# Batch 1's hit sum, second normalisation, transpose and routing put at other places in the engines' streams

### What does this kernel compute?

```
def _L0_xattn_ref(h, adj_raw, Wq, Wk, gamma_raw):
    ...
    topk_vals = jax.lax.top_k(sim, k)[0]          # k = 76 of 256
    threshold = topk_vals[:, :, -1:]
    sparse_mask = (sim >= threshold).astype(sim.dtype)
    A_learned = jax.nn.sigmoid(sim) * sparse_mask
    A_learned = (A_learned + jnp.swapaxes(A_learned, -1, -2)) * 0.5
    gamma = jax.nn.sigmoid(gamma_raw)
    return (1.0 - gamma) * adj_raw + gamma * A_learned

def _L0_ffn_ref(x, gate_w, w1, w2, w3, ws1, ws2, ws3):
    xf = x.reshape(-1, DIM)
    scores = jax.nn.softmax(xf @ gate_w.T, axis=-1)
    weights, idx = jax.lax.top_k(scores, K)       # K = 2 of E = 8
    h = jnp.einsum('td,eid->eti', xf, w1)
    g = jax.nn.silu(h) * jnp.einsum('td,eid->eti', xf, w3)
    eo = jnp.einsum('eti,edi->etd', g, w2)
    comb = jnp.einsum('tke,tk->te', jax.nn.one_hot(idx, E, dtype=xf.dtype), weights)
    y = jnp.einsum('etd,te->td', eo, comb)
    z = jax.nn.silu(xf @ ws1.T) * (xf @ ws3.T) @ ws2.T
    return (y + z).reshape(shape)

x = x + _L0_xattn_ref(ctx_512, _layernorm(x, axis=-1), ...)
x = x + _L0_ffn_ref(_layernorm(x, axis=-1), ...)
```

### What does the change do?

On TensorE, `sum_hits(1)` goes from ahead of `up(0, 1)` to behind it, and `transpose_z(1)` from behind `up(0, 4)` to inside it, ahead of its last quarter. The scaling of batch 1's z goes from ScalarE to VectorE (`norm2_first` becomes `normed2(b)`, called for batches 0 and 1), and GpSimd leaves out two small operations for it. In VectorE's stream, `gate_values(0, 0)` goes ahead of `lower_up(3, 0)`, the load of batch 1's hit sum ahead of its `select`, `residual1(1)` ahead of `gate_values(0, 2)`, and `route_b(0)` from ahead of `low_g(0, 0)` to behind `gate_values(0, 4)`.

```diff
--- before.py
+++ after.py
@@ -435,7 +435,7 @@
             def norm2(b):
                 pool.wait_ge(stats2_ready, b + 1)
                 link(nc.gpsimd.tensor_scalar(var2[:, :], mv2[:, :, 1], 1e-5, None, ALU.add))
-                if b == 0:
+                if b <= 1:
                     nc.gpsimd.tensor_tensor(rs2[:, :], var2[:, :], minus_half[:, :], ALU.pow).then_inc(rs2_ready, 1)
                 else:
                     link(nc.gpsimd.tensor_tensor(rs2[:, :], var2[:, :], minus_half[:, :], ALU.pow))
@@ -766,7 +766,6 @@
             second_balance(2)
             tanh_logits(0)
             silu(0, 3)
-            normed2(1)
             last_pivot(2)
             silu(0, 4)
             high_z(1)
@@ -996,7 +995,7 @@
                     dve.wait_ge(dve_self, near_mark[t])
                     last = pick_kth(t)
                 last.then_inc(kth_ready, 1)
-                if b >= 1:
+                if b >= 2:
                     load_hits(b)
                 dve.wait_ge(kth_ready, b + 1)
                 dve.wait_ge(sig_ready, b + 1)
@@ -1056,12 +1055,12 @@
                 dve.wait_ge(x1_ready, b + 1)
                 stats(x1[b % 3], st2, mv2, stats2_ready)
 
-            def norm2_first():
-
-                dve.wait_ge(rs2_ready, 1)
-                dve.wait_ge(stats2_ready, 1)
-                for t in range(T):
-                    nc.vector.tensor_scalar(z[:, t, :], x1[0][:, t, :], mv2[:, t, 0:1], rs2[:, t:t + 1],
+            def normed2(b):
+
+                dve.wait_ge(rs2_ready, b + 1)
+                dve.wait_ge(stats2_ready, b + 1)
+                for t in range(T):
+                    nc.vector.tensor_scalar(z[:, t, :], x1[b % 3][:, t, :], mv2[:, t, 0:1], rs2[:, t:t + 1],
                                             ALU.subtract, ALU.mult).then_inc(z_ready, 1)
 
             def low_z(b):
@@ -1188,7 +1187,7 @@
             add_masked0()
             residual1(0)
             score_stats(2)
-            norm2_first()
+            normed2(0)
             lower_up(1, 0)
             count_above(1)
             low_z(0)
@@ -1196,22 +1195,24 @@
             drop_above(1)
             take_near(1, 0)
             take_near(1, 1)
+            gate_values(0, 0)
             lower_up(3, 0)
-            gate_values(0, 0)
+            read_hits(1)
             lower_up(3, 1)
-            read_hits(1)
+            load_hits(1)
             select(1)
+            gate_values(0, 1)
             norm1(2)
-            gate_values(0, 1)
+            residual1(1)
             gate_values(0, 2)
-            residual1(1)
             route_a(0)
-            route_b(0)
+            normed2(1)
+            gate_values(0, 3)
             low_g(0, 0)
             score_stats(3)
-            gate_values(0, 3)
             low_z(1)
             gate_values(0, 4)
+            route_b(0)
             count_above(2)
             gate_values(1, 0)
             drop_above(2)
@@ -1397,6 +1398,8 @@
                     return
                 for a, (bank, ready) in enumerate(((ps_h, h_ready), (ps_u, u_ready))):
                     for n, e in enumerate(experts_of(s)):
+                        if (b, s) == (0, SLOTS - 1) and (a, n) == (1, 1):
+                            transpose_z(1)
                         dst = bank[i % 2][:, n * N:(n + 1) * N]
                         m = 0
                         for w, zz in ((up_hi, z_hi), (up_lo, z_hi), (up_hi, z_lo)):
@@ -1476,14 +1479,13 @@
             transpose_z(0)
             keep_warm(2)
             up(0, 0)
+            up(0, 1)
             sum_hits(1)
-            up(0, 1)
             up(0, 2)
             transpose_masked(1)
             logits(0)
             up(0, 3)
             up(0, 4)
-            transpose_z(1)
             down(0, 0)
             up(1, 0)
             up(1, 1)
```

### What did one profiled run look like?

The page is one execution under the profiler, slowest core; times in us unless marked ns, Lnnn a source line. Parts: engine busy times, 40 slices in busy tenths (PEclk is TensorE's granted clock), DMA queues, the critical chain, the costliest instruction groups (busy, mean ns, idle before and its releaser), DMA issues.

```text
span 111.3 us, 2540 instructions
## 1 busy us (share of the span) xinstructions
PE 104.8 (94%) x834; PEld 101.7 (91%) x834; DVE 85.3 (77%) x276; ACT 61.2 (55%) x155; POOL 71.0 (64%) x141
## 2 busy tenths in 40 slices
PE   6999599798999999999999999999999999999990
PEld 6778499787999989999999999999999999999990
DVE  6677989899899969989649989962998877283241
ACT  4159998999797779922499054135425060154100
POOL 4036888769999799868899837663091550645700
PEclk9999999999999999999999999999999999999999
DMA  1699995000000074000005502002900037420002
GB/s 43 159 338 358 306 381 185 3 0 0 0 3 6 3 174 203 0 9 0 0 3 171 215 0 94 0 3 77 297 12 3 0 103 197 180 94 0 0 6 94
DMA packets 8159, 10.35 MB, mean 93 GB/s; under 512 B 1936, under 2 KB 6544, under 8 KB 8144
## 3 DMA queue, kind: packets, MB, share of 16 engines
q1 hardware_dynamic: 7776, 10.13, 28.5%
q10 hardware_dynamic: 368, 0.04, 0.3%
HBM read 9.09 MB, written 1.08 MB: 91 GB/s over the span
## 4 chain that ended last, share of the span: by engine, by line
PE 79%; POOL 12%; DVE 4%; issue 3%; POOLq 0%; DVEq 0%
PE ps_h L1411 23%; PE ps_u L1411 22%; PE ps_y L1439 20%; PE ps_a L1439 3%; PE ps_c L1358 3%; PE ps_u L1284 2%; POOL up_lo L353 2%; PE ps_b L1341 1%; PE ps_a L1329 1%; PE ps_h L1293 1%; PE ps_c L1300 1%; POOL rs L373 1%; DVE st L872 1%; POOL not_over L422 1%; POOL dev L407 1%
## 5 line engine op out<-in xcount | busy, mean ns | idle before, releaser
L454 POOL TENSOR_TENSOR gc<-prod,weights 128x512 f32<-128x512 f32 x16 | 26.8, 1686 | 18.0 <-DMA weights<-gates 9.0
L701 ACT ACTIVATE sil<-ps_h 128x512 f32<-128x512 f32 (+1 forms) x20 | 10.7, 546 | 14.3 <-PE ps_h L1411 14.3
L1439 PE MATMUL ps_y<-dn_hi,g_hi 128*128 128x256 f32 x63 | 18.0, 286 | 0.0
L1439 PE MATMUL ps_y<-dn_hi,g_lo 128*128 128x256 f32 x63 | 17.7, 281 | 0.0
L1439 PE MATMUL ps_y<-dn_lo,g_hi 128*128 128x256 f32 x63 | 17.7, 281 | 0.0
L712 ACT ACTIVATE g_hi<-gc 128x512 fp32r<-128x512 f32 x16 | 9.7, 629 | 12.4 <-POOL gc L454 12.4
L1140 DVE TENSOR_TENSOR g_lo<-gc,g_hi 128x512 fp32r<-128x512 f32 x16 | 13.0, 831 | 3.6 <-ACT g_hi L712 3.5
L1411 PE MATMUL ps_h<-z_hi,up_hi 128*128 128x256 f32 x70 | 14.6, 290 | 0.0
L1411 PE MATMUL ps_h<-z_lo,up_hi 128*128 128x256 f32 x70 | 14.1, 283 | 0.0
L1411 PE MATMUL ps_u<-z_hi,up_hi 128*128 128x256 f32 x70 | 14.0, 282 | 0.0
L1284 PE MATMUL ps_u<-ones 128*128 128x128 f32 x90 | 13.1, 297 | 1.0 <-POOL ones L459 1.0
(11 more groups left out here) (210 smaller groups left out, 252.1 us busy)
## 6 DMA issues: line engine op xcount, KB each, us to landing
weights<-gates SPq DMA_DIRECT2D x8, 512.0 KB, 4.5
x_sb<-in_x SPq DMA_DIRECT2D x4, 256.0 KB, 6.1
up_raw<-in_w1t SPq DMA_DIRECT2D x4, 256.0 KB, 5.8
up_raw<-in_w3t SPq DMA_DIRECT2D x4, 256.0 KB, 6.0
dn_raw<-in_w2t SPq DMA_DIRECT2D x4, 256.0 KB, 6.3
out_x<-fin SPq DMA_DIRECT2D x3, 256.0 KB, 2.1
out_x<-fin SPq DMA_DIRECT2D x2, 128.0 KB, 1.7
ctx_sb<-in_ctxT SPq DMA_DIRECT2D x1, 192.0 KB, 3.8
```

The lines of the kernel that those rows point to most:

```text
L454: nc.gpsimd.tensor_tensor(gc[k % 2][:, :].rearrange("p (n t q) -> p n t q", n=2, t=T), prod[s][:, :].rearrange("p (n t q) -> p n t q", n=2 ...
L701: nc.scalar.activation(sil[i % 2][:, :w], ps_h[i % 2][:, :w], ACT.Silu).then_inc(silu_ready, 1)
L1439: last = nc.tensor.matmul(dst[:, t * D:(t + 1) * D], g[s][:, tok], w[:, e, :], start=(s == 0 and first and m == 0), stop=(s == SLOTS - 1 a ...
```

### How long did it take before?

| what | value |
|---|---|
| time, median of 3 runs (lowest to highest) | 113.32 us (113.22 to 113.59) |
| the profiled execution's own time, its span | 113.09 us, 111.3 us |
| TensorE busy (share of the span) | 104.8 us (94%) |
| VectorE, GpSimd, ScalarE busy | 85.3 us (77%), 71.0 us (64%), 61.2 us (55%) |
| TensorE in the chain that ended last | 79% |
| TensorE busy from 26 to 38 us, and from 41 to 100 us | 12.00 of 12.00 us, and 59.00 of 59.00 us |
| granted clock, every stretch | 1.00 |

### What was expected?

TensorE, hardly idle from 26 us, was taken to bound the kernel; its lead of about 1 us is spent waiting for z of batch 2, so 113.3 + 1.7 gives 115.0 us, 8 times in 10 between 113.9 and 115.9 us.

### Did it help?

New time over old: 1.0286, so slower.

| what | before | after |
|---|---|---|
| time, median of 6 runs each (lowest to highest) | 113.27 us (112.43 to 113.59) | 116.22 us (115.95 to 117.11) |
| ratio, 95% interval | 1 | 1.0286 (1.0234 to 1.0338) |
| the profiled execution's own time, its span | 113.09 us, 111.3 us | 116.04 us, 114.2 us |
| mean granted TensorE clock of the span | 1.00 | 0.985 |

What follows compares the result with a forecast made beforehand.

Steps and rivals of the forecast that it cites:

- Late weights: Routing of batch 0 behind slot 4's product: combine weights at about 41.3 us, where they came at 37.10 us.
- The lead of TensorE: Hit sum of batch 1 (0.52 us) and low-half wait (about 0.5 us) go: TensorE about 1 us ahead at 41 us.
- the end slips with it: At the transpose of z of batch 2: late z delays TensorE and the end by 1.7 us; earlier lead spent waiting.
- the 1.7 us or more of the forecast: GpSimd's first two gates end at 50.0 us or later, so batch 2's residual, begun at 48.26 us, slips this much.
- The forecast path: Late gates delay batch 2's residual, then GpSimd's norms and ScalarE's z without a gap, then TensorE's transpose: 1.7 us.

Runs made afterwards that it cites:

- the run made to measure it: The changed kernel with 10 matmuls of ones ahead of the transpose of mask 2: 115.74 us, median of four; ratio 1.0202 to the kernel before.

### Why was the prediction right in direction and too low in size?

The prediction was 115.0 us, from 113.9 to 115.9 us; the kernel took 116.22 us.

- **Main cause.** The routing of batch 0 was moved behind the product of slot 4, so GpSimd's first two gates (its products with the routing weights, 3.18 us together) began at 46.46 us in place of 43.65 us and ran beside VectorE's two masks of batch 2. Each mask reads two tensors from SBUF, started while a gate ran, and was held by it: the two took 3.07 us in place of 0.88 us. TensorE waited 2.76 us for them. With that move alone undone the kernel took 113.46 us against 113.13 us before; with the gates as late but cut to 0.49 us, in one run, 112.99 us. With the gates held back until the masks were written the masks took 0.88 us again, though the time was 117.05 us, as VectorE's next product then waited 1.81 us for a gate.
- **Late weights: close.** Weights ready at about 41.3 us, back from memory at 46.7 to 47.5 us, and gates from 46.7 us or later were forecast; the weights were ready at 40.97 us and the gates began at 46.46 us.
- **The lead of TensorE: right that it comes, wrong on where it goes.** The hit sum no longer waited and the low half of z came in time; an advance of about 1 us was forecast at 41 us, and 1.4 us was there at 47.3 us. It was to be spent in front of the transpose of z of batch 2, and was spent at the mask. Even with the routing put back, a lead of 0.85 us ahead of the hit sum of batch 2 had shrunk to 0.02 us by the second half slot behind the mask.
- **The step that failed: "the end slips with it", 1.7 us, with the lead spent in front of the transpose of z of batch 2.** TensorE did not wait there. The z of batch 2 was ready at 58.20 us in place of 56.36 us, 1.84 us later, but TensorE came to it later still, at 59.28 us. It had waited 2.76 us at the transposes of the mask, from 47.34 to 50.10 us. The prediction did not name the masks at all, neither their place beside the late gates nor TensorE's wait for them. The trace of before already had a sign:

```profile
46.28 0.70 DVE L977 SCALAR_TENSOR_TENSOR kth_pick<-above,count,near 128x16 f32<-128x16 f32 x1
```

  This is the first pick of the k-th largest score of batch 2. It took 0.70 us where the second, behind the gates, took 0.23 us, and it ended with the gates (at 46.98 and 46.94 us).
- **A size that was right in part by luck.** The 1.84 us by which z slipped look like the 1.7 us or more of the forecast. But the gates ended at 49.64 us and not at 50.0 us or later, and the last 0.48 us before the residual of batch 2 (50.12 us) were its wait for the held masks.
- **The second cost that was not seen.** During the wait TensorE was busy 0.14 of 2.80 us, and from 50 to 52 us its granted clock was 0.50, the 1.2 GHz level. The transposes took 1.09 us in place of 0.51 us and the next half slot (12 matmuls) 2.42 us in place of 1.42 us, 1.6 us together. The sum: a lead of 1.4 us, less 2.8 us of waiting, less 1.6 us at the low clock, is 3.0 us lost; 2.95 us were measured. Where matmuls of a constant filled the wait, the clock stayed at 1.00, the transposes took 0.44 us and the half slot 1.43 us. What that is worth at the end is by estimate at most about 1.1 us, since z was ready only 1.1 us before TensorE came to it; the run made to measure it gave 0.9 us less, within overlapping intervals.
- **What stays open.** The forecast path would have cost something even without the hold. The gates ended 1.38 us behind the old start of the residual (49.64 against 48.26 us), and z had no slack before (ready at 56.36 us, TensorE there at 56.33 us), so an estimate from these rows is that about 1.4 us of the 2.95 us would have been lost at z if the masks had not been held. No run took away the hold alone and left the gates where they were, so this share is argued and not shown.

The Trainium skill, "SBUF — State Buffer", section "Who interferes with whom", says that a VectorE instruction with two SBUF inputs contends with a GpSimd instruction that reads SBUF, that whichever is first holds the port pair for its whole instruction, and that a VectorE instruction with at most one SBUF input, outside the modes that use two ports, does not contend. This case's traces agree: where the routing alone was moved, the mask that began 0.14 us before a gate took 0.48 us and the one behind it 1.69 us, and `gate_values` (VectorE's product), which reads one tensor from SBUF and one from PSUM, took 0.69 us in the kernel after at 58.80 us, beside a gate (the pair ran from 57.04 to 60.22 us), and 0.68 us at 49.86 us, beside none.

The Trainium skill, "TensorE: Matmul & The Clock Gate", section "What's actually happening", says that the clock runs at half or at full rate, that half is its default and that activity releases it. The trace agrees: 0.50 after the wait of 2.76 us, 1.00 where matmuls filled that wait.

### What carries over to other kernels?

When an operation moves, look at what will run beside it on other engines, not only at what waits for it: list the instructions of VectorE with two SBUF inputs in the stretch where a long GpSimd instruction will land (here 0.88 us of masks became 3.07 us). An instruction much longer than its like that ends together with another engine's may be a held one; here the profile counted it as busy (2.80 of 2.80 us on VectorE while TensorE waited). And a wait on TensorE can be charged twice, once as itself (2.76 us) and once as the work behind it at half the clock (1.6 us).

### What did the runs show that was not expected?

- With the routing put back, a 128x16 instruction on VectorE took 1.55 us, beside GpSimd's gates that ended at 47.10 us, where it takes 0.20 us alone; the profile shows no wait for it.
- A wait of 1.78 us on TensorE, in the kernel with the late routing alone, left the granted clock at 1.00; one of 2.76 us, in the kernel after, was followed by 0.50.
- 22 matmuls of f32 ones ran as 44 instructions of about 0.11 us each (5.01 us in all).
- With GpSimd's gates held until the masks were written, the next wait was for a buffer: the product of the next batch waited until the gate had read the old one (1.81 us).
